# A ViT tower with 66 small experts on eight cores: gate and up products in two column tiles of 64 weight columns, the down product on the whole array

## The chip, the cores and the metric

The kernel runs on the 8 cores of one Trainium2 chip. Each core takes two of the sixteen images (98 tokens), and has all the weights to itself; the cores exchange nothing. The metric is the device time of one execution on the slowest core, in microseconds (us), as the median over several executions.

## The reference

Three stages follow each other, on tokens of width 128:

```python
x = patches @ W_patch + b_patch + pos_embed        # tokens from 16x16 patches, width 128
h = norm(spinor-weighted x) @ W_out + b_out        # tokenizer
h = h + attn(layernorm(h))                         # 8 heads of 16, decay mask, group norm
z = layernorm(h)
shared = sum over e < 2  of (silu(z @ sWg[e]) * (z @ sWu[e])) @ sWd[e]
routed = sum over e < 64 of (silu(z @ Wg[e]) * (z @ Wu[e])) @ Wd[e] * gate[:, e]
out = h + shared + routed + z                      # gate: softmax, top 6 of 64, renormalised
```

All expert weights are 128x128 in float32. The kernel computes all 64 routed experts for all tokens and multiplies each result by its gate, which is zero for most.

## The kernel before, in words

Everything is float32 (only a filler product is bfloat16), written instruction by instruction with a program for each engine and semaphores between them. What is called a product below is one call of the matrix multiply; in the trace a float32 product leaves two records on PE (TensorE) and, where it has a load of its own for each, two on PEld (its weight load). A matrix multiply takes the stationary operand (the "weights" in the array, at most 128 columns) and streams the moving operand past it; each stationary column gives one partition of the output in PSUM.

**Stages.** The tokenizer and the attention (lines 686 to 774) are a chain of small products with work of VectorE, ScalarE and GpSimd between them. While TensorE would wait there, it runs filler products of constants into an unused bank (`keep_clock`, lines 681 to 684, counts in `FILL`, line 61). Some products of this stage have a stationary operand on few partitions: line 710 and line 724 one, line 699 nine, line 744 four tiles of 32 (`ROW_TILE`, the four head groups).

**Experts.** The 66 experts (two shared ones first) are grouped in `UNITS` (lines 50 to 52): one of 2, fourteen of 4, then 2, 2, 2, 1, 1. The weights lie in `raw_w`, gate, up and down side by side, and come in six DMAs from SyncE (`LOADS`). For each expert:

- gate and up products: `first_product` (line 776). The stationary operand is a 128x128 weight, the moving operand the 98 tokens `x2T` (`hc2T` for unit 0), and the output is 128 partitions x 98, features by tokens. Gates of unit n go to PSUM bank n mod 3, ups to bank 3 + n mod 3, each expert in its slot of 98 columns.
- ScalarE makes silu of a whole unit's gates (line 403), VectorE multiplies by the ups (line 607) into `hid`.
- down product: `down` (line 798, the product in line 807). The stationary operand is `hid` (98 columns), the moving operand the 128x128 down weight, the output 98 partitions x 128, tokens by features. VectorE multiplies each by its gate and adds it up (line 629).

**Order.** TensorE's order is the Python loop of lines 830 to 838: for each expert of unit n its gate and its up, then one down of unit n - 2 (`LAG`). So in most of the kernel gate, up and down follow each other, and at the end, in the small units, two downs may follow a pair. The waits of TensorE there are for `a_silu` and `v_hid` (the bank of a unit three back is read), `v_hid` (the operand of down is written), `v_sum` (the down bank is read) and, at the first expert of a load, the load. A unit's last gate and last up raise `p_gate` and `p_up`; the last down raises `p_down`.

Of the kernel before, what the change touches and what calls it, by code (L numbers as in the profile page):

```python
# [27 lines left out]
DIM = 128  # L28
# [27 lines left out]
assert LOAD_START[-1] == ALL_EXPERTS  # L56
RING = 3
DOWN_BANKS = (6, 7)
LAG = 2

FILL = (25, 3, 1, 9, 10, 9, 20, 8, 9, 24, 10)
# [41 lines left out]
def build(nc, embed_d, mats_d, gn_d, coord_d, pair_d, experts_d, out):  # L103
    with ExitStack() as ctx:
        def sb(name, shape, dt=F32):
            return ctx.enter_context(nc.sbuf_tensor(name, shape, dt))
# [5 lines left out]
        raw_w = sb("raw_w", [128, ALL_EXPERTS, WCOLS])  # L112
# [74 lines left out]
        hc2T = sb("hc2T", [DIM, TOK])  # L187
# [4 lines left out]
        x2T = sb("x2T", [DIM, TOK])  # L192
# [14 lines left out]
        ps = ctx.enter_context(nc.psum_tensor("ps", [128, 8, 512], F32))  # L207
# [45 lines left out]
        def slot(i):  # L253
            return slice(i * TOK, (i + 1) * TOK)

        def attended(half):

            return ps[0:TOK, (7, 3)[half], 0:HALF * (HD + 1)].rearrange("p (h d) -> p h d", d=HD + 1)

        def down_product(n, i):  # L260

            i = 0 if n == 0 else i

            bank = DOWN_BANKS[n % 2] if n < len(UNITS) - RING else n % RING
            return ps[0:TOK, bank, i * DIM:(i + 1) * DIM]
# [412 lines left out]
        def _(pe):  # L678
            mm = nc.tensor.matmul
# [8 lines left out]
            for k in range(KCHUNKS):  # L688
# [3 lines left out]
                last = mm(ps[:, 0, 0:TOK], chunk[:, TOK:], chunk[:, 0:TOK], start=(k == 0), stop=(k == KCHUNKS - 1))  # L692
# [4 lines left out]
               stop=True).then_inc(p_m, 1)  # L697
# [10 lines left out]
               stop=True).then_inc(p_man, 1)  # L708
# [3 lines left out]
               stop=True).then_inc(p_bias, 1)  # L712
# [29 lines left out]
            for t in range(TILES):  # L742
                tile = slice(t * ROW_TILE, (t + 1) * ROW_TILE)
                mm(ps[0:TOK, 3 + t, 0:TILE_HEADS * TOK], kT[tile, :], q_one[tile, :, :], start=True,  # L744
                   stop=True).then_inc(p_score, 1)
            pe.wait_ge(v_vcen, 1)
            for head in range(HEADS):
                if head % TILE_HEADS == 0:
                    pe.wait_ge(v_attn, head // TILE_HEADS + 1)
                half, i = divmod(head, HALF)  # L750
                last = mm(attended(half)[:, i, :], attn[:, head, :], val_cen[:, head, :], start=True, stop=True)  # L751
# [21 lines left out]
               stop=True).then_inc(p_turn_hc2, 1)  # L773
            keep_clock(4, FILL[10])

            def first_product(n, i, part, done):

                e, k = UNITS[n][i], n % RING
                ins = mm(ps[:, RING * part + k, slot(i)], raw_w[:, e, part * DIM:(part + 1) * DIM],  # L779
                         hc2T[:] if n == 0 else x2T[:], start=True, stop=True)  # L780
                if i == len(UNITS[n]) - 1:
                    ins.then_inc(done, 1)

            def gate_up(n, i):

                e = UNITS[n][i]
                if e in LOAD_START:
                    pe.wait_ge(in_experts[LOAD_START.index(e)], 16)
                for part, done, freed in ((0, p_gate, a_silu), (1, p_up, v_hid)):
                    if i == 0 and n >= RING:  # L790
                        pe.wait_ge(freed, n - RING + 1)
                    first_product(n, i, part, done)
# [5 lines left out]
            def down(n, i):  # L798

                e, last = UNITS[n][i], i == len(UNITS[n]) - 1  # L800
                if i == 0:
                    if n == 0:
                        pe.wait_ge(v_logit, 1)
                    pe.wait_ge(v_hid, n + 1)
                    if 2 <= n < len(UNITS) - RING:
                        pe.wait_ge(v_sum, sums_after[n - 2])
                ins = mm(down_product(n, i), hid[:, n % RING, slot(i)], raw_w[:, e, 2 * DIM:], start=(n > 0 or i == 0),  # L807
                         stop=(n > 0 or last))
                if last:
                    ins.then_inc(p_down, 1)  # L810


            pe.wait_ge(in_experts[0], 16)
            pe.wait_ge(a_hc2T, 1)
            first_product(0, 0, 0, p_gate)
            first_product(0, 0, 1, p_up)
            for i in range(1, SHARED):
                gate_up(0, i)
# [11 lines left out]
            for n in range(1, len(UNITS)):  # L830
                downs = list(range(len(UNITS[n - LAG]))) if n >= LAG else []
                for i in range(len(UNITS[n])):
                    gate_up(n, i)
                    for _ in range(len(downs) // (len(UNITS[n]) - i)):
                        down(n - LAG, downs.pop(0))
            for n in range(len(UNITS) - LAG, len(UNITS)):
                for i in range(len(UNITS[n])):
# [49 lines left out]
```

## Time and profile before

| what | value |
|---|---|
| time, median of 3 executions | 81.05 us (80.83 to 81.17) |
| span of the profiled execution, slowest core (core 4) | 77.3 us |
| spans of the other cores | 70.9 to 77.2 us |
| time of the profiled execution outside its span | not recorded by itself; the median less the span is 3.75 us |
| PE, PEld, DVE, ACT, POOL busy | 91%, 87%, 54%, 25%, 9% of the span |
| mean granted TensorE clock of core 4 | 0.87 (1.00 from 32.4 us to the end of the products) |

The span runs from a core's first instruction to its last; the time is what the execution took in all. Busy shares of PE and PEld overlap: a load of one product may run beside the product before it. "PEclk" is the share of the full clock of 2.4 GHz that TensorE is granted; 0.50 is 1.2 GHz. A PE record's duration holds the way through the array too, so that records overlap; the pace is read from the distance of their starts.

### The profile page before, as it was taken

The numbers are of one execution on the slowest core, as the hardware profiler recorded it, in microseconds if no ns is written. First come the engines' busy times: TensorE is split into PE (matmuls) and PEld (weight loads), VectorE is DVE, ScalarE is ACT, GpSimd is POOL, SyncE is SP. The second block draws the span as 40 slices with busy tenths as digits, with TensorE's granted clock in tenths as the row PEclk, the third lists the DMA queues.
The fourth block names the chain that finished last, engine by engine and source line by source line (L and its number), as shares of the span: only waits on it lengthen the run. The fifth ranks groups of instructions, "written<-read, shape, count | busy, mean of one in ns | idle before, by whom it ended". The sixth has DMA issues, their size and how long they took to land.

```text
span 77.3 us, 1585 instructions; the slowest of 8 cores (70.9 to 77.3 us)
## 1 busy us (share of the span) xinstructions
PE 70.4 (91%) x604; PEld 67.3 (87%) x604; DVE 41.7 (54%) x163; ACT 19.0 (25%) x47; POOL 6.8 (9%) x23
## 2 busy tenths in 40 slices
PE   5952999999969999999999999999999999999940
PEld 5751779799859999999999999999999999999930
DVE  1000526455575452334895477447744774499990
ACT  5100124103111441149722202220222022211300
POOL 3000602110206242000000000000000000000000
PEclk9998555555697555999999999999999999999999
DMA  0979999999999999999999987000000000000000
GB/s 2 247 121 228 289 264 343 315 334 362 314 362 334 348 305 334 362 314 305 353 353 343 372 277 285 10 0 0 0 8 0 0 0 0 0 4 4 0 0 26
DMA packets 2089, 14.53 MB, mean 188 GB/s; under 512 B 243, under 2 KB 1207, under 8 KB 1314
## 3 DMA queue, kind: packets, MB, share of 16 engines
q1 hardware_dynamic: 2082, 14.44, 59.5%
q8 instruction: 4, 0.07, 0.3%
q14 instruction: 3, 0.02, 0.1%
HBM read 14.39 MB, written 0.05 MB: 187 GB/s over the span
## 4 chain that ended last, share of the span: by engine, by line
PE 85%; DMA 7%; DVE 2%; SPq 2%; issue 1%
PE ps L779 37%; PE ps L807 18%; PE ps L684 14%; DMA embed_in<-in_embed 7%; PE ps L751 2%; SPq L272 2%; DVE sums L629 1%; PE ps L692 1%; PE ps L696 1%; PE ps L711 1%; PE ps L724 1%; PE ps L710 1%; PE ps L744 1%; PE ps L767 1%; PE ps L722 1%
## 5 line engine op out<-in xcount | busy, mean ns | idle before, releaser
L779 PE MATMUL ps<-x2T,raw_w 128*128 128x98 f32 x256 | 36.7, 270 | 0.0
L779 PEld LDWEIGHTS ps<-x2T,raw_w 128*128 128x128 f32 x256 | 33.1, 192 | 0.1
L807 PE MATMUL ps<-raw_w,hid 128*98 128x128 f32 x132 | 24.1, 274 | 0.0
L629 DVE SCALAR_TENSOR_TENSOR sums<-ps,gate,sums 98x128 f32<-98x128 f32 x63 | 17.8, 344 | 10.8 <-PE ps L807 10.6
L807 PEld LDWEIGHTS ps<-raw_w,hid 128*98 128x98 f32 x132 | 16.5, 167 | 0.0
L684 PE MATMUL ps<-const-bfloat16-1.0 128*128 128x128 bf16 x128 | 15.0, 304 | 0.8 <-PEq L880 0.8
L403 ACT ACTIVATE silu<-ps 128x392 f32<-128x392 f32 (+2 forms) x19 | 8.4, 445 | 28.5 <-PE ps L779 28.5
L684 PEld LDWEIGHTS ps<-const-bfloat16-1.0 128*128 128x128 bf16 x128 | 13.6, 147 | 1.5 <-issue 1.4
L607 DVE TENSOR_TENSOR hid<-silu,ps 128x392 f32<-128x392 f32 (+2 forms) x20 | 9.6, 482 | 1.4 <-ACT silu L403 1.2
L692 PE MATMUL ps<-embed_in 128*128 128x98 f32 x12 | 2.4, 323 | 2.5 <-DMA embed_in<-in_embed 2.5
L692 PEld LDWEIGHTS ps<-embed_in 128*128 128x128 f32 x12 | 1.8, 210 | 3.1 <-DMA embed_in<-in_embed 3.1
L457 DVE SCALAR_TENSOR_TENSOR xT<-ps,embed_in 128x98 f32<-128x98 f32 x1 | 0.3, 319 | 7.0 <-PE ps L692 7.0
L344 ACT ACT_TABLE_LOAD x3 | 3.8, 1283 | 0.8 <-PEq L880 0.8
L751 PEld LDWEIGHTS ps<-val_cen,attn 98*98 98x98 f32 x16 | 1.5, 166 | 0.9 <-issue 0.9
L300 POOL TENSOR_TENSOR rstd<-var_eps,half_neg 98x1 f32<-98x1 f32 x3 | 1.7, 561 | 5.9 <-DVE row_sq L424 5.9
L751 PE MATMUL ps<-val_cen,attn 98*98 98x17 f32 x16 | 1.5, 238 | 0.6 <-DVE attn L537 0.6
L347 ACT ACTIVATE embed_in<-ps 128x128 f32<-128x128 f32 x1 | 0.3, 278 | 7.0 <-PE ps L696 7.0
L537 DVE TENSOR_TENSOR attn<-ps,decay 98x196 f32<-98x196 f32 x4 | 1.2, 354 | 0.9 <-PE ps L744 0.9
L598 DVE COPY x2T<-ps 128x98 f32<-128x98 f32 x1 | 0.3, 259 | 2.5 <-PE ps L821 2.5
L407 ACT ACT_TABLE_LOAD x1 | 1.3, 1283 | 0.0
L347 ACT ACTIVATE g_sum<-ps 98x4 f32<-98x4 f32 x2 | 0.3, 174 | 3.7 <-PE ps L751 3.7
L441 DVE SCALAR_TENSOR_TENSOR decay_bit<-pair,gam 98x49 f32<-98x49 f32 x5 | 1.2, 261 | 0.0
(144 smaller groups left out, 53.0 us busy)
## 6 DMA issues: line engine op xcount, KB each, us to landing
raw_w<-in_experts SPq DMA_DIRECT2D x5, 2304.0 KB, 29.4
raw_w<-in_experts SPq DMA_DIRECT2D x1, 1152.0 KB, 9.1
embed_in<-in_embed SPq DMA_DIRECT2D x2, 226.0 KB, 3.1
pair<-in_pair SPq DMA_DIRECT2D x1, 263.4 KB
mats<-in_mats SPq DMA_DIRECT2D x1, 226.0 KB, 6.1
embed_in<-in_embed SPq DMA_DIRECT2D x1, 140.5 KB, 5.6
embed_in<-in_embed SPq DMA_DIRECT2D x1, 113.0 KB, 4.1
gn<-in_gn SPq DMA_DIRECT2D x1, 98.0 KB
```

The costliest lines, as they stand in the source:

```text
L272: sp.dma_start(embed_in[:, cols], embed_d[:, cols]).then_inc(loaded, 16)
L300: nc.gpsimd.tensor_tensor(rstd[:, stage:stage + 1], var_eps[:, stage:stage + 1], half_neg[:], ALU.pow).then_inc(g_rstd_ready, 1)
L344: nc.scalar.activation(warm[:, 4 + i:5 + i], warm[:, 0:1], function).then_inc(a_warm, 1)
L403: nc.scalar.activation(silu[:, n % RING, unit_cols(n)], source, ACT.Silu).then_inc(a_silu, 1)
L407: nc.scalar.activation(prob[:, 0:EXPERTS], logit[:], ACT.Exp).then_inc(a_exp, 1)
L607: nc.vector.tensor_tensor(hid[:, k, cols], silu[:, k, cols], ps[:, RING + k, cols], ALU.mult).then_inc(v_hid, 1)
L629: ins = nc.vector.scalar_tensor_tensor(out=own, in0=down_product(n, i), scalar=weight, in1=own, op0=ALU.mult, op1=ALU.add)
L684: mm(ps[:, bank, 0:DIM], filler, filler, start=True, stop=True)
L692: last = mm(ps[:, 0, 0:TOK], chunk[:, TOK:], chunk[:, 0:TOK], start=(k == 0), stop=(k == KCHUNKS - 1))
L751: last = mm(attended(half)[:, i, :], attn[:, head, :], val_cen[:, head, :], start=True, stop=True)
L779: ins = mm(ps[:, RING * part + k, slot(i)], raw_w[:, e, part * DIM:(part + 1) * DIM], hc2T[:] if n == 0 else x2T[:], start=True, stop=True)
L807: ins = mm(down_product(n, i), hid[:, n % RING, slot(i)], raw_w[:, e, 2 * DIM:], start=(n > 0 or i == 0), stop=(n > 0 or last))
```

## The change

Each gate and each up product, which had a stationary operand of 128 columns, becomes two with 64 columns each: weight columns 0 to 63 give output partitions 0 to 63, columns 64 to 127 give partitions 64 to 127. Bank, slot, moving operand and accumulation flags stay. The semaphore is raised by the second of the two. The down product and everything else stay as they are. Line numbers behind the change are higher by 2 up to the function, and by 5 behind it: the gate and up products are line 784 there, the down product line 812.

```diff
 DOWN_BANKS = (6, 7)
+COL_TILE = 64
+WEIGHT_COLS = [slice(c, c + COL_TILE) for c in range(0, DIM, COL_TILE)]
 LAG = 2
@@
             def first_product(n, i, part, done):
 
                 e, k = UNITS[n][i], n % RING
-                ins = mm(ps[:, RING * part + k, slot(i)], raw_w[:, e, part * DIM:(part + 1) * DIM],
-                         hc2T[:] if n == 0 else x2T[:], start=True, stop=True)
+                moving = hc2T[:] if n == 0 else x2T[:]
+                for rows in WEIGHT_COLS:
+                    first = part * DIM + rows.start
+                    last = mm(ps[rows, RING * part + k, slot(i)], raw_w[:, e, first:first + COL_TILE], moving, start=True,
+                              stop=True)
                 if i == len(UNITS[n]) - 1:
-                    ins.then_inc(done, 1)
+                    last.then_inc(done, 1)
```

The order on TensorE where the experts begin: unit 0 (the gate and up products on `hc2T`), three products of the layer norm and the router, then the first seven routed experts without a down, then the alternation. `ps` is PSUM; the numbers behind it are output partitions x columns, and xN counts products that follow each other. Before:

```order
L779 MATMUL ps<-hc2T,raw_w 128x98 x4
L821 MATMUL ps<-ident,n 128x98
L823 MATMUL ps<-mats,hc2T 98x64
L826 MATMUL ps<-rstd_diag,const-float32-1.0 128x98
L779 MATMUL ps<-x2T,raw_w 128x98 x14
L807 MATMUL ps<-raw_w,hid 98x128
L779 MATMUL ps<-x2T,raw_w 128x98 x2
```

And with the change:

```order
L784 MATMUL ps<-hc2T,raw_w 64x98 x8
L826 MATMUL ps<-ident,n 128x98
L828 MATMUL ps<-mats,hc2T 98x64
L831 MATMUL ps<-rstd_diag,const-float32-1.0 128x98
L784 MATMUL ps<-x2T,raw_w 64x98 x28
L812 MATMUL ps<-raw_w,hid 98x128
L784 MATMUL ps<-x2T,raw_w 64x98 x4
```

Nothing changes places; each run of gate and up products is twice as long, with outputs of 64 partitions, and the products between the runs have outputs of 98 or 128 partitions as before. From the first down on, such runs and downs alternate: 57 runs of one expert (x4) and 58 runs of downs follow the run of x28.

The end of TensorE's program, with the waits of each product. Before:

```order
L807 MATMUL ps<-raw_w,hid 98x128 [waits v_sum,v_hid]
L807 MATMUL ps<-raw_w,hid 98x128
L779 MATMUL ps<-x2T,raw_w 128x98 [waits a_silu]
L779 MATMUL ps<-x2T,raw_w 128x98 [waits v_hid]
L807 MATMUL ps<-raw_w,hid 98x128 [waits v_hid]
```

And with the change:

```order
L812 MATMUL ps<-raw_w,hid 98x128 [waits v_sum,v_hid]
L812 MATMUL ps<-raw_w,hid 98x128
L784 MATMUL ps<-x2T,raw_w 64x98 [waits a_silu]
L784 MATMUL ps<-x2T,raw_w 64x98
L784 MATMUL ps<-x2T,raw_w 64x98 [waits v_hid]
L784 MATMUL ps<-x2T,raw_w 64x98
L812 MATMUL ps<-raw_w,hid 98x128 [waits v_hid]
```

The waits stay where they were, on the first half of a gate or an up; the second half has none. The other engines' orders differ in line numbers alone.

## Rows read from the trace of the kernel before

**Rows 1.** The page: span, busy shares, granted clock and DMA in 40 slices.

```profile
span 77.3 us, 1585 instructions; the slowest of 8 cores (70.9 to 77.3 us)
PE 70.4 (91%) x604; PEld 67.3 (87%) x604; DVE 41.7 (54%) x163; ACT 19.0 (25%) x47; POOL 6.8 (9%) x23
...
PEclk9998555555697555999999999999999999999999
DMA  0979999999999999999999987000000000000000
```

**Rows 2.** The page: the chain that ended last, share of the span by line.

```profile
PE ps L779 37%; PE ps L807 18%; PE ps L684 14%; DMA embed_in<-in_embed 7%; PE ps L751 2%; SPq L272 2%; DVE sums L629 1%; PE ps L692 1%; PE ps L696 1%; PE ps L711 1%; PE ps L724 1%; PE ps L710 1%; PE ps L744 1%; PE ps L767 1%; PE ps L722 1%
```

**Rows 3.** Windows, core 4, PE, PEld, DVE, ACT, POOL busy (count), clock, DMA, GB/s.

```profile
50.00:60.00 10.00, 10.00 (x96) 10.00 (x96) 6.10 (x20) 1.99 (x4) 0.00 (x0) 1.00 0.01 2
```

**Rows 4.** Timeline of core 4: start us, us from first start to last end, engine.

```profile
49.83 0.53 PEld L779 LDWEIGHTS ps<-x2T,raw_w 128*128 128x128 f32 x4
49.93 0.58 PE L779 MATMUL ps<-x2T,raw_w 128*128 128x98 f32 x4
50.35 0.39 PE L807 MATMUL ps<-raw_w,hid 128*98 128x128 f32 x2
50.58 0.58 PE L779 MATMUL ps<-x2T,raw_w 128*128 128x98 f32 x4
```

**Rows 5.** The page's costliest groups: busy us, mean ns of one, idle before.

```profile
L779 PE MATMUL ps<-x2T,raw_w 128*128 128x98 f32 x256 | 36.7, 270 | 0.0
L779 PEld LDWEIGHTS ps<-x2T,raw_w 128*128 128x128 f32 x256 | 33.1, 192 | 0.1
...
L807 PE MATMUL ps<-raw_w,hid 128*98 128x128 f32 x132 | 24.1, 274 | 0.0
L629 DVE SCALAR_TENSOR_TENSOR sums<-ps,gate,sums 98x128 f32<-98x128 f32 x63 | 17.8, 344 | 10.8 <-PE ps L807 10.6
```

**Rows 6.** Timeline of core 4: products with 98 stationary and 17 moving columns.

```profile
22.08 1.53 PE L751 MATMUL ps<-val_cen,attn 98*98 98x17 f32 x16 [0.60 <-DVE attn L537]
```

**Rows 7.** Timeline of core 4: the four row tiles, all records, and second halves alone.

```profile
20.89 0.26 PEld L744 LDWEIGHTS ps<-q_one,kT 32*98 32x98 f32 x8
20.89 0.59 PE L744 MATMUL ps<-q_one,kT 32*98 32x196 f32 x8
...
21.14 0.34 PE L744 MATMUL ps<-q_one,kT 32*98 32x196 f32 x4
```

**Rows 8.** Timeline of core 5, at full clock: into a one-row product and out.

```profile
8.38 0.39 PE L707 MATMUL ps<-embed_in,xT 128*98 128x132 f32 x2
8.70 0.46 PE L710 MATMUL ps<-coord 1*98 1x128 f32 x2
...
8.70 0.24 PEld L710 LDWEIGHTS ps<-coord 1*98 1x98 f32 x2
9.08 0.41 PEld L711 LDWEIGHTS ps<-mats 128*98 128x98 f32 x2
```

**Rows 9.** Windows and timeline of core 4 around its loss of clock.

```profile
20.80:23.40 2.60, 2.00 (x27) 1.61 (x25) 1.50 (x7) 0.29 (x2) 0.27 (x2) 1.00 0.99 340
...
24.20:30.80 6.60, 6.60 (x55) 6.57 (x55) 3.06 (x17) 1.95 (x4) 2.33 (x5) 0.50 1.02 339
...
17.54 0.63 PE L733 MATMUL ps<-hc1T,mats 128*128 128x98 f32 x2
17.97 0.63 PE L736 MATMUL ps<-rstd_diag,const-float32-1.0 98*128 98x98 f32 x2
```

**Rows 10.** Timeline of core 4: unit 0, and the run of 14 products' start.

```profile
30.84 1.09 PE L779 MATMUL ps<-hc2T,raw_w 128*128 128x98 f32 x8
31.77 0.25 PE L821 MATMUL ps<-ident,n 98*128 98x98 f32 x1
...
32.37 3.37 PE L779 MATMUL ps<-x2T,raw_w 128*128 128x98 f32 x28
```

**Rows 11.** Timeline of core 4: the end.

```profile
73.29 1.08 PE L807 MATMUL ps<-raw_w,hid 128*98 128x128 f32 x8
...
73.93 1.13 DVE L629 SCALAR_TENSOR_TENSOR sums<-ps,gate,sums 98x128 f32<-98x128 f32 x4
75.09 0.29 DVE L675 TENSOR_TENSOR out_sb<-sums 98x128 f32<-98x128 f32 x1
```

## The prediction

> **What bounds the kernel now.** I read the page first: PE is busy for 91% of the span, the weight loads for 87%, VectorE for 54% [rows 1]. The chain that ended last says where it matters: gate and up products 37% of the span, downs 18%, the filler of the first half 14% [rows 2]. Windows of the expert stage show PE and PEld both busy without a gap, VectorE 61%, the DMAs over, the clock at 1.00 [rows 3]; no product there waited for anything, while VectorE's additions waited 10.6 us for downs [rows 5]. DMA ends in slice 25 of 40, some 48 us [rows 1], with weights to spare. So from 32.4 us on the time is TensorE's pace and nothing else.
>
> The pace must be read from starts, as records overlap (270 ns long each) [rows 5]. In the timeline one expert is six records: four for gate and up, two for down, and the pattern repeats from 49.93 to 50.58 [rows 4]; ten microseconds hold 96 records of PE [rows 3], with a few missing from the trace. Taking 0.642 us an expert, that is 0.107 a record, for gates, ups and downs alike.
>
> What sets 0.107? A weight load of 98 columns with only 17 moving columns has a pace of (1.53 - 0.24)/15 = 0.086 [rows 6], so loading costs about 0.00085 a column, and 128 columns give 0.107 to 0.11: **a gate or up record is bound by its load**. Streaming is cheaper for it: the second records of the row tiles start at 21.14, 0.25 after the first ones, of which 0.08 was the load (two rounds of loads last 0.26, one record 0.16), which leaves 0.163 for 196 moving columns [rows 7], or 0.082 for 98. A down record is bound by its 128 moving columns, 0.107, over a load of 98. What a split of gate and up could win is therefore 0.107 - 0.082 = 0.025 a record, if the two halves run beside each other; the downs win nothing.
>
> **The change part by part.**
>
> *Overlap of the two tiles.* No row shows two column tiles. The nearest is the four row tiles: four records start together, then four more 0.25 later, so eight records of 196 columns took 0.59 us, where one after another they would take 8 x 0.163 = 1.3 [rows 7]. Bounds: full overlap, 0.082 a pair of records; none, 0.163 a pair. I take full overlap, as the row shows. Each half's load of 64 columns is 64 x 0.00085 = 0.055, hidden behind the 0.082 of streaming if the two halves' loads run together, as the row tiles' do; 0.11 a pair if they queue. One expert's gate and up then stream 4 x 0.082 = 0.327 instead of 0.427.
>
> *Switching between tiled and whole array.* In the kernel before the array's shape hardly ever changes in the expert stage. With the change it changes twice an expert. The price stands in the first half, where a product with one row follows whole-array ones: on core 5 at full clock the two records of line 707 start at 8.38 and 8.49, the next load only at 8.70, together with its product [rows 8]. In an unbroken row the load would have run beside the product before. Of the 0.21 the streaming of 132 columns takes 0.11; 0.10 is emptying the array, and then 0.08 of load lies open. Back again: the second record of line 710 starts about 8.89 (8.70 + 0.46 - 0.27), the load of line 711 at 9.08, so 0.19, of which 0.107 streams: 0.085 [rows 8]. I take 0.09 for the emptying, plus the open load: 0.055 into the tiles, 0.085 into the downs.
>
> The Trainium skill's page "TensorEngine Tiling (Array Packing)", section "Tiling Modes", lists 128x64 as a configuration apart from 128x128 and says that changing the mode, not just the tile, drains TensorE. The row is a change of tile height; by the rule a change of width costs as much and the sum is mine below, and by the narrowest reading of the row (only height drains) it would be 74.5.
>
> *The period.* Into tiles 0.09 + 0.055, stream 0.327, into the down 0.09 + 0.085, two down records 0.214: 0.86 us an expert against 0.642, so +0.22. This holds for 57 runs of one expert: **+12.5 us**. The 58th run of downs, the last one, pays its entrance, +0.15. Runs of two downs pay once, which the count holds.
>
> *Where nothing alternates.* The first seven routed experts run 28 records at 0.107 [rows 10], which become 28 steps of 0.082: -0.70. Unit 0 (8 records, then the transpose of line 821 right behind, 0.93 later [rows 10]) wins 7 x 0.025 = 0.18, pays 0.09 at its start and 0.17 before line 821: +0.08; the load at 32.37 lies open already and shrinks by 0.05. Together -0.67.
>
> *The rest.* VectorE and ScalarE have the same instructions; with a longer period they wait more. TensorE issues two instructions more per product, and in the row tiles four loads start within 0.02 (0.26 - 0.16 - 0.08) of each other [rows 7], so issuing is no bound. The end after the last down, an addition of 1.13 beside it and one of 0.29 [rows 11], stays. SyncE's queue is untouched, and weights are needed later, not earlier, save in the first seven experts.
>
> Sum: 12.5 + 0.15 - 0.67 = +12.0. Against the profiled span 77.3 that is 89.3; its own time isn't recorded, and with the 3.75 us between the span and the median of 81.05 the forecast is **93.0 us**.
>
> **The rivals.**
>
> 1. *No emptying at a change of width: faster.* In the place of the alternation, expert after expert, the loads of the next shape start beside the products before as they do now. Then gate and up save 0.10 an expert, 57 x 0.10 + 0.70 + 0.15 = 6.6: **74.5 us**. For it: the row tiles start their loads next to each other [rows 7]. Against: that is within one shape, and both changes of shape in rows 8 show the gap. It decides where a switch costs under 0.05 all told. Chance 0.12.
> 2. *Emptying, but the two loads queue.* A pair takes 0.11: 0.145 + 0.44 + 0.175 + 0.214 = 0.97 an expert, +0.33 x 57 + 0.15 + 0.1 = 19: **100**. For it: row tiles load from different partitions, column tiles from the same ones. Chance 0.08.
> 3. *Emptying, and no overlap at all*, since both tiles want the same 128 rows of moving data: 0.145 + 0.653 + 0.175 + 0.214 = 1.19, +0.545 x 57 = 31, and 0.057 x 28 + 0.5 = 2: **114**. Against: rows 7. Chance 0.05.
> 4. *No emptying, no overlap*: 0.653 + 0.214 = 0.87, +0.225 x 57 + 2 = 15: **96**. Chance 0.05.
> 5. *The clock falls.* Core 4 had it at 1.00 from 20.8 to 23.4, with 0.60 of idling and narrow products, and at 0.50 from 24.2 to 30.8, where a record takes 0.43/2 = 0.215 [rows 9]. With the change the array streams (0.327 + 0.214)/0.86 = 63% of the time, against 84% now. If it lost the clock, the expert takes about 1.6 us (0.653 + 0.427 of streaming, the rest switches); for a third of the stage that is 0.75 x 19 = +14 more: over **105**. Chance 0.02.
> 6. *It doesn't do what it says*: the halves run in whole-array mode with the same pace, or gain and price cancel at 0.05 a switch. **81**. Chance 0.02.
>
> On overlap of column tiles the Trainium skill's "TensorE: Matmul & The Clock Gate", section "Measured speedup vs the span model", has 2.38x for three. As an estimate from it, two tiles at 0.79 of full overlap would stream 0.41 an expert and give 98; no run here shows it yet.
>
> **How the numbers follow.** My forecast, emptying with overlap, has 0.66. Its own range is 90 to 97: an emptying of 0.07 to 0.12 moves it by 115 x 0.03 = 3.5. With rivals 2 and 4 and the milder half of rival 5 this makes 0.80, so the range is 90 to 102; 74.5 and 114 stay out. Faster by over 0.5% (which is what a measurement of this kernel can tell from no change) is rival 1: 0.12. Within: 0.02. Slower: 0.86.
>
> **What would show each step.** In the profile after, starts of an expert's pattern 0.86 apart, not 0.54 or 0.64; eight gate and up records in pairs that start within 0.02, pairs 0.082 apart; loads of 64 columns some 0.05 shorter than 192 ns; a gap of about 0.09 between the end of streaming and the first load of the next shape, at every change, with PEld's idle put down to issue; the run of seven experts shortened from 3.3 to about 2.6; the clock at 1.00 throughout. Wrong would be: loads of the downs starting beside the last gate and up records (rival 1), pairs 0.11 apart (rival 2), or halves that start one after another by 0.082 (rivals 3, 4).

## The result and the profile after

The kernel with the change took **91.32 us** (median of 4, 90.5 to 91.83) beside 81.06 (80.83 to 81.17) for the kernel before: +10.3 us, ratio 1.125, 95% interval [1.105, 1.144]. It is slower, as forecast, 1.7 us below the 93.0 predicted and inside its range. A second comparison (last of the experiments) gave 91.15 beside 79.0, +12.15, ratio 1.154 [1.149, 1.159]. Some executions of every kernel fall into a slower state; ratios and intervals use the others alone (for experiment 7 there is one), medians use all, so a ratio can differ from that of the two medians beside it.

The page of the changed kernel, slowest core (core 3), with the lines that answer to [rows 1] and [rows 2]; in the groups of section 5 the columns are line, engine, operation, tiles and shapes, count, then busy us, mean ns of one, and idle time before them:

```profile
span 90.1 us, 2113 instructions; the slowest of 8 cores (84.4 to 90.1 us)
PE 84.0 (93%) x868; PEld 65.5 (73%) x868; DVE 42.0 (47%) x163; ACT 19.0 (21%) x47; POOL 6.8 (8%) x23
...
PEclk9999999999755699999999999999999999999999
DMA  1979999999999999989995000000000000000000
...
PE ps L784 35%; PE ps L812 27%; PE ps L686 12%; DMA embed_in<-in_embed 6%; PE ps L753 2%; PE ps L694 1%; DVE sums L631 1%; SPq L274 1%; PE ps L698 1%; PE ps L713 1%; PE ps L726 1%; PE ps L712 1%; PE ps L746 1%; PE ps L769 1%; PE ps L724 1%
...
L784 PE MATMUL ps<-x2T,raw_w 128*64 128x98 f32 x512 | 34.4, 259 | 0.0
L784 PEld LDWEIGHTS ps<-x2T,raw_w 128*64 128x64 f32 x512 | 23.2, 136 | 8.3
L812 PE MATMUL ps<-raw_w,hid 128*98 128x128 f32 x132 | 28.5, 308 | 0.0
L631 DVE SCALAR_TENSOR_TENSOR sums<-ps,gate,sums 98x128 f32<-98x128 f32 x63 | 17.8, 344 | 22.1 <-PE ps L812 22.1
L812 PEld LDWEIGHTS ps<-raw_w,hid 128*98 128x98 f32 x132 | 16.1, 163 | 7.0
```

PE is still "busy" for 93%, with no idle time before its products. That is the trap of this profile: a record's end is modelled and holds the way through the array, so the emptying hides inside busy time. The weight loads tell the truth: PEld fell from 87% [rows 1] to 73%, and it stands idle 8.3 us before line 784's loads and 7.0 us before line 812's. The downs, whose shape did not change, rose from 18% of the chain [rows 2] to 27%. VectorE's additions waited 22.1 us for downs, against 10.6 before [rows 5]. The clock is 1.00 in the expert stage, and DMA ends in slice 22, so neither is the cause.

A window of ten microseconds in the stage, core 3 (PE, PEld, DVE, ACT, POOL busy with counts, clock, DMA share, GB/s), answering to [rows 3]:

```profile
50.00:60.00 10.00, 10.00 (x116) 6.94 (x117) 4.78 (x15) 1.21 (x3) 0.00 (x0) 1.00 0.01 2
```

116 records at ten an expert, those at the window's ends counted too, make some 0.86 to 0.88 us an expert. The timeline of core 3 gives the pattern directly (start, length, engine, line, shape, count), answering to [rows 4]:

```profile
50.16 0.37 PEld L784 LDWEIGHTS ps<-x2T,raw_w 128*64 128x64 f32 x8
50.16 0.56 PE L784 MATMUL ps<-x2T,raw_w 128*64 128x98 f32 x8
...
50.65 0.25 PEld L812 LDWEIGHTS ps<-raw_w,hid 128*98 128x98 f32 x2
50.65 0.46 PE L812 MATMUL ps<-raw_w,hid 128*98 128x128 f32 x2
51.04 0.37 PEld L784 LDWEIGHTS ps<-x2T,raw_w 128*64 128x64 f32 x8
51.04 0.56 PE L784 MATMUL ps<-x2T,raw_w 128*64 128x98 f32 x8
```

From 50.16 to 51.04 an expert takes **0.879 us** (starts to the nanosecond: 50.159 and 51.038). In [rows 4] the loads stand in one unbroken row; here the last of the eight loads ends at 50.53 and the down's load begins only at 50.65, and after the down's loads end at 50.90 nothing loads until 51.04. The first pair by itself (x2 counts the two records that fall into a narrow stretch):

```profile
50.16 0.14 PEld L784 LDWEIGHTS ps<-x2T,raw_w 128*64 128x64 f32 x2
50.16 0.30 PE L784 MATMUL ps<-x2T,raw_w 128*64 128x98 f32 x2
```

Two loads together last 0.14, and one alone 136 ns: both halves load at once and stream at once. By the starts of the single records the halves are 7 ns apart; the pairs follow at 0.135 (the first one, with its load open) and then at 0.084, 0.084. The last gate and up record starts at 50.471 and the down's load at 50.647, 0.176 later, of which 0.082 is streaming and **0.094 emptying**; the other way, from the second down record (50.837) to the next load (51.038), 0.201 is 0.107 of streaming and 0.094 of emptying. Open loads: 0.082 into the downs, about 0.055 into the tiles. The switches of one expert cost 0.879 - 4 x 0.084 - 2 x 0.107 = **0.329 us**.

Where nothing alternates the change gains. Unit 0, the seven experts and the first down behind them, core 3, answering to [rows 10]:

```profile
30.85 0.89 PE L784 MATMUL ps<-hc2T,raw_w 128*64 128x98 f32 x16
31.67 0.30 PE L826 MATMUL ps<-ident,n 98*128 98x98 f32 x1
...
32.33 2.58 PE L784 MATMUL ps<-x2T,raw_w 128*64 128x98 f32 x56
34.84 0.46 PE L812 MATMUL ps<-raw_w,hid 128*98 128x128 f32 x2
```

The first down of the kernel before, core 4, behind the run that starts at 32.37:

```profile
35.58 0.38 PE L807 MATMUL ps<-raw_w,hid 128*98 128x128 f32 x2
```

Unit 0 took 0.82 from its first product to the transpose behind it, against 0.93. The run of seven experts took 2.51 up to the first down, against 3.20. That run also shows the true size of the gain: whole-array records there start 0.112 apart, pairs of tiles 0.084. (In the alternation of the kernel before five of an expert's six steps are 0.109 to 0.112 and one is 0.086, which makes the mean of 0.107.) In the whole expert stage, from the start of the first product on `x2T` to the start of the last down, every core went from 41.72 to 54.51 us: **+12.79**. This stage is what the experiments below are compared by, since it is the same on every core of a kernel while the first half differs by some microseconds.

### The profile page after: what moved, and what is told of

It is laid out like the page before. It is cut to its first block, busy times and chain, and to the rows that moved or that the text cites. A ratio compares the mean times of both kernels' runs of the same rounds, so it can differ in the third digit from the quotient of the medians.

```text
span 90.1 us, 2113 instructions; the slowest of 8 cores (84.4 to 90.1 us)
## 1 busy us (share of the span) xinstructions
PE 84.0 (93%) x868; PEld 65.5 (73%) x868; DVE 42.0 (47%) x163; ACT 19.0 (21%) x47; POOL 6.8 (8%) x23
## 4 chain that ended last, share of the span: by engine, by line
PE 87%; DMA 6%; DVE 2%; SPq 1%; issue 1%
PE ps L784 35%; PE ps L812 27%; PE ps L686 12%; DMA embed_in<-in_embed 6%; PE ps L753 2%; PE ps L694 1%; DVE sums L631 1%; SPq L274 1%; PE ps L698 1%; PE ps L713 1%; PE ps L726 1%; PE ps L712 1%; PE ps L746 1%; PE ps L769 1%; PE ps L724 1%
## 5 line engine op out<-in xcount | busy, mean ns | idle before, releaser
L784 PE MATMUL ps<-x2T,raw_w 128*64 128x98 f32 x512 | 34.4, 259 | 0.0
L784 PEld LDWEIGHTS ps<-x2T,raw_w 128*64 128x64 f32 x512 | 23.2, 136 | 8.3
L812 PE MATMUL ps<-raw_w,hid 128*98 128x128 f32 x132 | 28.5, 308 | 0.0
L631 DVE SCALAR_TENSOR_TENSOR sums<-ps,gate,sums 98x128 f32<-98x128 f32 x63 | 17.8, 344 | 22.1 <-PE ps L812 22.1
L686 PEld LDWEIGHTS ps<-const-bfloat16-1.0 128*128 128x128 bf16 x128 | 13.5, 145 | 1.5 <-issue 1.4
L694 PE MATMUL ps<-embed_in 128*128 128x98 f32 x12 | 3.2, 441 | 1.7 <-DMA embed_in<-in_embed 1.6
L694 PEld LDWEIGHTS ps<-embed_in 128*128 128x128 f32 x12 | 2.7, 323 | 2.2 <-DMA embed_in<-in_embed 2.2
```

The source lines that it names most:

```text
L631: ins = nc.vector.scalar_tensor_tensor(out=own, in0=down_product(n, i), scalar=weight, in1=own, op0=ALU.mult, op1=ALU.add)
L686: mm(ps[:, bank, 0:DIM], filler, filler, start=True, stop=True)
L784: last = mm(ps[rows, RING * part + k, slot(i)], raw_w[:, e, first:first + COL_TILE], moving, start=True, stop=True)
```

## The experiments

The theory: going from the whole array to the tiles and back costs about 0.33 us each time (a there-and-back), and the overlap of the two halves is full. Rivals: the cost lies in the tiled products themselves (halves that hinder each other, or twice the instructions), or in the downs, or in the order. Every run is compared with the kernel before on its own chip.

**1. Down products tiled too: no change of shape is left.** The 98 tokens of `hid` are split at 64.

```diff
+TOKEN_COLS = [slice(0, 64), slice(64, TOK)]
-                ins = mm(down_product(n, i), hid[:, n % RING, slot(i)], raw_w[:, e, 2 * DIM:], ...
+                for rows in TOKEN_COLS:
+                    ins = mm(down_product(n, i)[rows], hid[:, n % RING, i * TOK + rows.start:i * TOK + rows.stop],
+                             raw_w[:, e, 2 * DIM:], ...
```

> The down product is split too: its 98 stationary columns become tiles of 64 and 34, so that the expert stage never leaves the tiled array. My theory (the split itself saves 0.023 us a record of gate and up, and all the loss is the two switches of array shape an expert, 0.094 of emptying plus the open load each): an expert takes 4 x 0.084 + 2 x 0.107 = 0.55 us, no gap on PEld, and the time is 81.06 - 57 x 0.09 - 0.7 = about 75. Rival (the tiled mode itself is slow, for instance each product or each half pays something): an expert at 0.64 or above, the time 81 or more.

75.98 us (75.18 to 77.95, 6 executions) beside 79.1 (78.48 to 80.3, 17): ratio **0.950** [0.944, 0.957]. With more instructions than the change, the stage took 37.8 to 40.3 us by core instead of 54.51. Timeline of core 2:

```profile
57.04 0.55 PE L785 MATMUL ps<-x2T,raw_w 128*64 128x98 f32 x8
57.38 0.43 PE L814 MATMUL ps<-raw_w,hid 128*64 128x128 f32 x4
57.60 0.55 PE L785 MATMUL ps<-x2T,raw_w 128*64 128x98 f32 x8
```

57.04 to 57.60: 0.555 us an expert (before 0.642, change 0.879), and a down's first record starts 0.34 behind the first gate record with no gap: emptying is gone together with the change of shape. So the cost belongs to the switch and not to tiles, halves or instruction counts.

The spread between cores was not expected. Page and waits of core 2 (us in total, times, longest), and its timeline around the long one:

```profile
q8 instruction: 8, 0.13, 0.7%
...
PE ps L785 <- issue: 1.9, 1, 1.9
...
PE ps L814 <- issue: 0.8, 1, 0.8
```

```profile
43.37 0.43 PE L785 MATMUL ps<-x2T,raw_w 128*64 128x98 f32 x5
45.72 0.30 PE L785 MATMUL ps<-x2T,raw_w 128*64 128x98 f32 x2 [1.91 <-issue]
```

TensorE stands still for 1.91 us in the middle of an expert, waiting for nothing that the profile shows ("issue"). Queue 8 fetches the program in blocks of 16 KB (8 for 0.13 MB). During the long gap the weight DMAs fill the engines:

```profile
43.81:45.70 1.89, 0.00 (x0) 0.00 (x0) 0.28 (x1) 0.00 (x0) 0.00 (x0) 1.00 1.04 351
```

During the later one, 51.77 to 52.55, they have just ended (DMA share 0.00). The kernel before and the change have no such wait. Experiments 6, 7 and 9 are about this.

**2. The change, with the experts grouped by unit.** All gate and up products of a unit, then its downs: 40 fewer there-and-backs.

```diff
                     gate_up(n, i)
-                    for _ in range(len(downs) // (len(UNITS[n]) - i)):
-                        down(n - LAG, downs.pop(0))
+                for i in downs:
+                    down(n - LAG, i)
```

> The changed kernel, with all gate and up products of a unit ahead of the unit's downs, so that there are 18 pairs of switches instead of 57. My theory (price by the switch, 0.325 us a pair: 2 x 0.094 of emptying, 0.055 and 0.082 of open loads): the 39 pairs saved give back 12.7 us less nothing, so about 91.3 - 12.7 = 78.6 to 81, with four experts in 2.5 us. Rival (price by the product or the record): 91 as before the regrouping.

78.45 us (78.0 to 79.52, 10) beside 79.1: ratio 0.993 [0.988, 0.998]. The stage took 41.57, 12.94 less than with the change: **0.32 us** for each of the 40 (the expectation had counted 39). Timeline of core 3, one unit of four:

```profile
60.33 1.57 PE L784 MATMUL ps<-x2T,raw_w 128*64 128x98 f32 x32
61.82 1.12 PE L812 MATMUL ps<-raw_w,hid 128*98 128x128 f32 x8
62.87 0.30 PE L784 MATMUL ps<-x2T,raw_w 128*64 128x98 f32 x2
```

60.33 to 62.87 is 2.54 for four experts; from the sizes above, 16 x 0.084 + 8 x 0.107 + 0.329 = 2.53.

**8. Its control: the kernel before with the same order.** The same edit on the whole-array kernel, since regrouping might by itself gain or lose.

> The kernel before (whole array everywhere), with all gate and up products of a unit ahead of the unit's downs. This is the control of the regrouping. My theory: order alone is worth nothing where no shape changes, an expert stays at 0.642 us, 0 from before. Rival (regrouping itself helps or hurts by hidden waits): a change of over 0.5%.

79.48 us (78.77 to 80.0, 4) beside 78.68: ratio 1.014 [1.006, 1.023], stage 42.61 against 41.72. So the order itself costs: of the 0.89, 0.45 lie before the first down (3.65 into the stage instead of 3.20, as a unit's gates and ups are now finished first) and 0.44 behind it. Had experiment 2 lost the same 0.89, its 40 there-and-backs would be worth (12.94 + 0.89)/40 = 0.35. What it did lose by the order can be read in part: its first down comes 0.34 later than with the change (2.85 into the stage against 2.51), and from the first down to the last it is 13.27 shorter, 0.332 for each of the 40. The price is 0.32 to 0.35 by this route, and 0.329 by the records.

**3. Only the downs tiled, gate and up whole.** Experiment 1's edit on the kernel before.

> Gate and up as in the kernel before, on the whole array; the down product alone in tiles of 64 and 34 columns. Nothing can be saved, as a down is bound by its 128 moving columns; the same 57 pairs of switches come in. My theory: an expert takes 0.107 + 3 x 0.107 + 0.082 + 0.094 (gate and up with their first load open) + 0.055 + 2 x 0.107 + 0.094 = 0.97 us, +0.325 x 57 = 18.5 over before, so about 99.6. Rival (the price hangs on the 64-column gate and up products): no change from before, 81.

97.77 us (97.48 to 98.59, 6) beside 79.1: ratio **1.238** [1.225, 1.251]; stage 61.02, +19.3. Timeline of core 4:

```profile
60.38 0.43 PE L809 MATMUL ps<-raw_w,hid 128*64 128x128 f32 x4
60.75 0.69 PE L780 MATMUL ps<-x2T,raw_w 128*128 128x98 f32 x4
61.36 0.43 PE L809 MATMUL ps<-raw_w,hid 128*64 128x128 f32 x4
```

0.98 an expert. The mirrored change gains nothing in its tiled part (a down is bound by its 128 moving columns either way) and pays the switch in full, 0.98 - 0.642 = 0.34. Two changes of the same tiling, each slower alone by 15% and 24%, are 5% faster together.

**4. Half the work in the tiles.** The change without the second half of each gate and up; the features 64 to 127 of `hid` are left out of the computation (set to zero once).

```diff
-                for rows in WEIGHT_COLS:
+                for rows in WEIGHT_COLS[:1]:
```

> The changed kernel without the second half (weight columns 64 to 127) of every gate and up product; hid's upper half is zero, written once by GpSimd at the start, and VectorE and ScalarE work on the lower 64 partitions. This leaves out half of every hidden layer. My theory (the two halves run fully beside each other): nothing is saved, an expert stays at 0.87 to 0.88 us, the time at 91. Rival (the halves share a resource, partly one after another): up to 4 x 0.082 less an expert, down to 73; at half an overlap 82.

91.28 us (91.09 to 91.64, 4) beside 79.1: ratio 1.154 [1.146, 1.161]. The stage took 54.12, only 0.39 less than with both halves, 7 ns for each of 57 experts, which is the offset of the second tile. Timeline of core 0:

```profile
60.06 0.55 PE L788 MATMUL ps<-x2T,raw_w 128*64 128x98 f32 x4
60.54 0.46 PE L816 MATMUL ps<-raw_w,hid 128*98 128x128 f32 x2
60.94 0.55 PE L788 MATMUL ps<-x2T,raw_w 128*64 128x98 f32 x4
```

0.88 with half the records. The second half is free, its load and its stream: rivals 2 and 3 of the prediction are out. The Trainium skill's page "TensorE: Matmul & The Clock Gate", section "The mechanism", lets a weight load overlap running products only where the row group differs. Here both tiles use all 128 rows, as all products of [rows 3] do, where loads and products are both busy without a gap, and the measurement decides: the second tile's load costs nothing, and the overlap is full, where the 2.38x of its section "Measured speedup vs the span model" had given the prediction's estimate of 98.

**5. Four column tiles of 32.** If the price is that of switching and not of tiles, more of them change little.

```diff
-COL_TILE = 64
+COL_TILE = 32
```

> The changed kernel with gate and up products in four column tiles of 32 instead of two of 64; the downs stay on the whole array. My theory of the switches: same two of them an expert, the open load into the tiles falls from 0.055 to 0.03, so an expert goes from 0.88 to 0.86 or 0.87 and the stage from 54.5 to about 53.5. My theory of the gaps seen when the down was tiled too (TensorE's program is fetched in blocks of 16 KB, and while the weights still arrive a block comes late when the program is used up faster than some 40 instructions a us): here it is 36 instructions in 0.87 us, so gaps of 0.2 to 2 us come back before 51 us although the down is not tiled. Rival (those gaps belong to the tiled down): no gap.

96.32 us (94.74 to 97.73, 4) beside 78.68: ratio 1.209 [1.197, 1.221], stage 58.1 to 60.8. The time is far above what the pace gives; the timeline of core 0, late in the stage, shows the pace as the theory has it:

```profile
60.09 0.54 PE L784 MATMUL ps<-x2T,raw_w 128*32 128x98 f32 x16
60.56 0.46 PE L812 MATMUL ps<-raw_w,hid 128*98 128x128 f32 x2
60.95 0.54 PE L784 MATMUL ps<-x2T,raw_w 128*32 128x98 f32 x16
```

0.865 an expert, 0.014 below the change (the open load of 32 columns is some 0.027 shorter, and the starts of the further tiles, 7 ns apart, take half of that back). The rest is elsewhere; waits of the same core (us in total, times, longest) and its windows:

```profile
PE ps L784 <- issue: 2.8, 2, 2.3
```

```profile
34.00:36.60 2.60, 0.52 (x10) 0.38 (x10) 1.30 (x8) 2.41 (x4) 0.00 (x0) 1.00 1.07 354
36.60:40.00 3.40, 3.40 (x42) 2.04 (x45) 1.37 (x5) 0.50 (x1) 0.00 (x0) 0.50 1.02 320
40.00:44.00 4.00, 3.80 (x81) 2.42 (x77) 1.32 (x5) 0.50 (x1) 0.00 (x0) 1.00 0.99 340
```

TensorE stands still for 2.3 us, with the DMAs full at 354 GB/s; right behind, the granted clock is 0.50 for 3.4 us (42 records), then 1.00 again (81). On this core the gap costs twice, once itself and once in the clock. Gaps of 2.7 to 4.2 us in total lie on every core, where 0.2 to 2 were expected. On seven of the eight cores the clock then fell to 0.50, on six for 3.4 us and on core 6 for 6.8; core 1 kept 1.00 after a gap of 3.1, and why is open. So the time says nothing on the question asked; the pace does.

**6. Experiment 1 with eleven loads of six experts.** If a block of the program waits behind large weight transfers, smaller ones might let it through.

```diff
-LOADS = [6, 12, 12, 12, 12, 12]
+LOADS = [6] * 11
```

> Gate, up and down tiled, and the expert weights in 11 loads of 6 experts (packets of 9 KB) instead of 6 loads of up to 12 (18 KB). Same bytes. My theory (a block of program waits behind the packets of weights that are queued before it on its DMA engine): shorter packets let it through sooner, the gaps of up to 2 us shrink by half, the time goes from 76.0 to about 75. Rival (the wait does not depend on the packets): 76.0 as with large loads.

74.78 us (73.83 to 75.18, 7) beside 78.68: ratio 0.951 [0.940, 0.962], the same as experiment 1's. The waits for issue are 0.5 to 2.0 us by core, 1.4 on the mean against 1.8 (0.7 to 3.1) in experiment 1. Inconclusive: the waits weren't halved, as had been expected, and the difference is less than that between cores.

**7. Experiment 1 without the later weight loads.** Only the first three DMAs are issued; the weights of the last 36 experts are left out, and their products use those of earlier ones.

```diff
+def weights_of(e):
+    return e if e < LOAD_START[3] else 6 + (e - 6) % 12
-            for i in range(len(LOADS)):
+            for i in range(3):
```

> Gate, up and down tiled; only the first three loads of weights are made (30 experts), and the later experts use those of experts 18 to 29 or earlier again in turn (which leaves out the weights of 36 experts and changes the result). The program is as long as before. My theory (gaps are late blocks of program, late because the DMA engines are full of weights): from about 30 us on the engines are free, no gap of TensorE is left, the expert stage takes 35.9 us on every core, and the time is about 74.2. Rival (a refill costs its gap whatever the DMAs do): gaps every 10.7 experts stay, stage 38 or more.

72.97 us (72.72 to 74.16, 5) beside 78.68: ratio 0.936 [0.921, 0.950]. The stage is 36.66 on every core. DMA row of the page, core 4, and its waits in the stage:

```profile
DMA  0888999999899993000000000000000000000001
...
PE ps L818 <- DVE hid L614: 0.2, 1, 0.2
```

With the same program (again 8 blocks on queue 8) and no weight traffic from slice 16 on, no wait for issue is left in the stage. It came out some 0.8 above the 35.9 expected: the wait for `hid` is 0.25 of it, and 0.35 more lies in two periods near the end of the stage (1.007 and 0.886 us, where an expert with two downs otherwise takes 0.773).

**9. Experiment 1 with tiles from unit 6 on only.** Before that everything is whole; so the fast consumption of the program begins later, and there is one switch in all.

```diff
+TILED_FROM = 6
-                for rows in WEIGHT_COLS:
+                for rows in WEIGHT_COLS if n >= TILED_FROM else [slice(0, DIM)]:
-                for rows in TOKEN_COLS:
+                for rows in TOKEN_COLS if n >= TILED_FROM - LAG else [slice(0, TOK)]:
```

> Everything on the whole array up to unit 5, and gate, up and down tiled from unit 6 on (expert 18, reached at about 41 us), with one change of shape in the expert stage. 48 experts at 0.555 instead of 0.642 save 4.2 us. My theory of the late blocks of program: most of the weights have arrived when the program is used up faster, so the gaps shrink to under 1 us a core and the spread of the stage over the cores, 2.5 us when all is tiled, to under 1; stage 37.5 to 38.5, ratio about 0.95. Rival (the gaps come with tiling at any time): stage 38 to 40 with the same spread.

75.36 us (74.84 to 76.04, 7) beside 79.0: ratio 0.951 [0.946, 0.957]. The stage took 38.27 or 38.28 on every core. All waits of TensorE on core 6, the slowest:

```profile
PE ps L696 <- DMA embed_in<-in_embed: 1.8, 1, 1.8
PE ps L688 <- PEq L888: 0.9, 1, 0.9
PE ps L755 <- DVE attn L541: 0.6, 1, 0.6
```

None of these lies in the stage: the gaps and the spread are gone. The time is that of experiment 1, as the whole-array experts cost about what the gaps did.

Experiments 7 and 9 take away the one and the other of two things, the weight traffic and the early fast pace, and each takes away the gaps. With all products tiled TensorE uses 24 instructions an expert (12 records of PE and 12 of PEld) in 0.555 us, 43 a us; the change uses 20 in 0.879, 23 a us, and experiment 2 31 a us, without gaps; experiment 5 uses 36 in 0.865, 42 a us, and has gaps.

That it is the program block that comes late can be read from the traces of experiments 1, 5 and 6. They have 42 waits for issue in the stage, over all cores. They always lie at the same instruction of TensorE, counted in the trace from the first product on `x2T`: behind 239, 495 or 751 in experiments 1 and 6, behind 208, 464 or 720 in experiment 5, which is steps of 256. And each ends 1.0 to 1.6 us after a packet of 16 KB on queue 8 has landed. On core 2 of experiment 1 the packet before the long gap's end runs from 43.23 to 44.11 and the product starts at 45.72; the next one runs from 50.32 to 51.25, and the second gap ends at 52.55. Queue 8 of that core from 43.2 to 44.2:

```profile
q8 instruction: 1, 0.02, 5.5%
```

In experiment 7, without the traffic, the blocks for the same places land 3.7 to 5.7 us before their first instruction starts, and with the change 3.5 us or more. The packets themselves take 0.9 to 1.5 us in either case, so a late one starts late. Why it does while weights are moving, and what fills the 1.0 to 1.6 us behind its landing, isn't shown. The Trainium skill's page "Runtime: NRT & Kernel Launch", section "Instruction fetch mechanics", has the program come in 16 KiB blocks (here 8 for 0.13 MB, which agrees) and says that the fetch is hidden because issue is slower. The waits of 0.5 to 4.2 us a core in experiments 1, 5 and 6, whose programs run straight through, say otherwise for a program used up this fast beside such traffic.

**10. The change again, unedited, beside experiment 9.**

> The changed kernel once more, beside the kernel before on the same chip. The stage grows by 12.8 us in the trace, the time grew by 10.3 where the two were compared first. If that difference lay in the chip or in the executions, the time is 78.9 + 12.6 = 91.5 here and the ratio 1.16; if the change gives 2 us back somewhere outside the expert stage, the time is 89.2 and the ratio 1.13 again.

91.15 us (91.06 to 91.61, 4) beside 79.0 (78.2 to 79.61, 11): +12.15, ratio 1.154 [1.149, 1.159], stage 54.51. The change repeats to 0.2%. The kernel before doesn't: 81.06 in the first comparison, 78.7 to 79.1 in the three later ones. Its stage is 41.72 in the trace read, so the 2 us lie in what is outside the stage or the span. In the 39 executions of it in the later comparisons the time exceeds the slowest core's span by 1.7 to 3.3 us, 2.0 on the median, and in the eight of the change by 1.7 to 1.9; the 3.75 of the first comparison stands outside both. Why stays open. The +12.15, between kernels that repeat, is the better measure of what the change costs.

## Why the prediction was right, and where its sizes were off

- *What bounds.* Right: TensorE's pace alone. Tiling everything moved the time with the pace, from 0.642 to 0.555 an expert.
- *Overlap of the two tiles.* Taken as full, from the row tiles of [rows 7]: shown by experiment 4. The pair measured 0.084 and not 0.082, and the second tile adds 0.007 before a switch.
- *Emptying.* Forecast 0.09 from the two changes of tile height in [rows 8], 0.094 measured, in both directions, with a change of width. The way back in [rows 8] isn't at full clock throughout, as was written: the clock of core 5 fell to 0.50 at about 9.0 us, between the last product on one row (8.89) and the load at 9.08. The 0.085 read from it rests on a stretch that was partly at half clock; the way in, at 1.00, carries the reading. The Trainium skill's page "TensorEngine Tiling (Array Packing)", section "Tiling Modes", has a drain for every change of mode; the change, experiment 3 and experiment 2's 40 there-and-backs agree, at 0.33 to 0.34 us each with the open loads.
- *Period.* 0.879 instead of 0.86: +0.237 an expert where +0.22 was used, 57 x 0.237 = 13.5 us in place of 12.5. The term was mis-sized by 1.0 us.
- *Seven experts and unit 0.* The seven experts up to their first down came to -0.69. The forecast has -0.70 and -0.05 for this stretch and its +0.15 for one entrance into a down, -0.60 together. It had the whole-array records at 0.107, but in this run they are 0.112 apart, as the 3.37 us of 28 in [rows 10] would have given. From unit 0's first product to the transpose, the forecast had -0.18 and +0.17, so -0.01; measured -0.11, as the open load comes behind the transpose's recorded start. Too small to matter.
- *Sum for the stage.* Without unit 0, which lies ahead of it, forecast +11.9; measured +12.79.
- *Time outside the span.* The larger error: 3.75 us, taken as the median less the span of one execution. The execution profiled after the change took 91.83 with a span of 90.1, so 1.73. A span of one execution and the median of others don't belong together. Together: 2.0 too much outside the span, 0.8 too little for the span itself (89.3 against 90.1), and 0.5 by which that execution lies above the median make the +1.7. The errors have opposite signs, so that the time came out this close is in part luck; the mechanism and the period don't rest on it.
- *Rivals.* 1 and 6 (no emptying) fall with the records and with experiments 1 and 3; 2, 3 and 4 (queueing, no overlap) with experiment 4. In 5, the clock, nothing happened: it was 1.00 through the stage with this change. But experiment 5 shows that the stage can lose it, after gaps of 2.3 to 3.9 us.

The best versions are those without a switch in the alternation: all products tiled, 0.95 of the kernel before, with eleven loads (74.78 us) or with tiles from unit 6 on (75.36, without gaps); by their ratios, 0.951 both, the two aren't told apart. In experiment 9 the comparison with the change is 75.36 to 91.15 on the same chip.

## What to carry to other kernels

Count changes of the array's shape before counting columns: here each there-and-back cost 0.33 us at full clock, as much as the stream of a whole expert's gate and up, and the split itself won only 0.09 an expert. Tile all products that alternate or none, or group them so that a switch is shared by many. And read TensorE's emptying from the idle time of its weight loads, since the products' own records show no gap.

## What was not expected of the hardware

- A load-bound float32 product of 128 stationary columns runs faster as two column tiles of 64 even where nothing else fills them: from 0.112 a record in an unbroken run (0.107 on the mean of an expert) to 0.084 a pair. The two loads of 64 columns start 7 ns apart and run at once.
- A program that TensorE uses up at 42 to 43 instructions a us, beside weight traffic of some 350 GB/s, shows waits for issue of 0.5 to 4.2 us a core, 256 instructions apart, each ending 1.0 to 1.6 us after a 16 KB block of the program has landed; at 23 and 31 a us, or without the traffic, there are none.
- After a gap of 2.3 us in that stage, the granted clock was 0.50 for 3.4 us on core 0 of experiment 5, and after one of 3.9 for 6.8 us on core 6; after one of 3.1, core 1 kept its clock.
